# Cross attention written out without loops, and the values stored by head, partition and tile

**Profiler page.** The page is one execution under the profiler, slowest core; times in us unless marked ns, Lnnn a source line. Parts: engine busy times, 40 slices in busy tenths (PEclk is TensorE's granted clock), DMA queues, the critical chain, the costliest instruction groups (busy, mean ns, idle before and its releaser), DMA issues. The chain is left out here.

```text
span 2976.7 us, 69151 instructions
## 1 busy us (share of the span) xinstructions
PE 2459.9 (83%) x22697; PEld 1389.6 (47%) x22704; DVE 2450.4 (82%) x5476; ACT 2163.7 (73%) x2732; POOL 641.2 (22%) x1514
## 2 busy tenths in 40 slices
PE   5999997989999577887888878878788788876997
PEld 2333333344444245554555545545455455543775
DVE  5888887866666589999999999999999999957334
ACT  5777774123333379999989989999999999964432
POOL 0000000012222233332333323323333233210000
PEclk9999998799999779999989989999999999987999
DMA  6000000123434579999999999999999999971001
GB/s 188 2 2 2 1 2 2 50 68 105 120 107 110 110 138 171 169 179 167 169 166 183 176 162 178 188 165 170 174 178 177 162 177 185 189 184 39 1 0 49
DMA packets 1114611, 354.65 MB, mean 119 GB/s; under 512 B 1074842, under 2 KB 1088906, under 8 KB 1114276
## 3 DMA queue, kind: packets, MB, share of 16 engines
q1 hardware_dynamic: 1114276, 350.69, 62.3%
HBM read 75.03 MB, written 39.90 MB: 39 GB/s over the span
## 5 line engine op out<-in xcount | busy, mean ns | idle before, releaser
L1260 DVE TENSOR_SCALAR_CACHE_REDUCE p_sc<-p_ps_s 128x1000 f32<-128x1000 f32 x1344 | 1515.8, 1195 | 76.8 <-PE p_ps_s L1161 44.5
L1237 ACT ACTIVATE p_e<-p_sc,p_bias,q_scales 128x3072 uint16<-128x3072 f32 x448 | 1291.4, 2883 | 110.6 <-POOL p_bias L1113 102.1
L1161 PE MATMUL p_ps_s<-p_kT,p_qs 96*128 96x500 bf16 x2688 | 863.6, 405 | 305.8 <-DVE p_sc L1260 285.1
L1189 PEld LDWEIGHTS p_ps_o<-p_vh,p_et 128*128 128x128 f16 (+1 forms) x10528 | 472.9, 98 | 375.5 <-issue 68.3
L1189 PE MATMUL p_ps_o<-p_vh,p_et 128*128 128x32 f16 (+1 forms) x10528 | 478.0, 178 | 26.5 <-DMA p_et<-p_e 18.3
L1161 PEld LDWEIGHTS p_ps_s<-p_kT,p_qs 96*128 96x128 bf16 x2688 | 164.1, 100 | 432.7 <-DVE p_sc L1260 380.7
L1172 PE MATMUL p_ps_t<-identb,p_e 128*128 128x128 bf16 x3360 | 283.0, 231 | 5.5 <-ACT p_et L1220 3.0
L783 POOL TENSOR_TENSOR p_kd<-p_kd,p_part 125x512 f32<-125x512 f32 x48 | 55.6, 1158 | 900.5 <-ACT p_part L835 900.5
L489 PE MATMUL p_ps_u<-p_pair,p_w 128*64 128x448 f32 x896 | 216.1, 581 | 21.7 <-DVE p_pair L320 18.2
L320 DVE TENSOR_SCALAR p_pair<-p_hn,p_hb 128x112 f32<-128x112 f32 x1120 | 218.3, 275 | 4.3 <-issue 2.9
L835 ACT ACTIVATE p_part<-p_kd 125x512 bf16<-125x512 f32 x48 | 30.3, 632 | 255.5 <-DVE p_kd L896 255.5
(11 more groups left out here) (180 smaller groups left out, 2857.5 us busy)
## 6 DMA issues: line engine op xcount, KB each, us to landing
k_parts_T<-p_kTs SPq DMA_DIRECT2D x96, 187.5 KB, 5.6
p_kT<-k_parts_T SPq DMA_DIRECT2D x96, 187.5 KB, 3.3
p_ctxT<-in_ctxT SPq DMA_DIRECT2D x24, 500.0 KB, 4.1
v_rows<-p_vf SPq DMA_DIRECT2D x48, 250.0 KB
p_vf<-v_rows SPq DMA_DIRECT2D x48, 192.0 KB, 3.3
p_et<-p_e SPq DMA_TRANSPOSE x448, 5.3
p_qs<-q_ints_T SPq DMA_DIRECT2D x48, 112.0 KB, 2.5
p_xa<-in_x SPq DMA_DIRECT2D x4, 896.0 KB, 9.6
```

The costliest lines, as they stand in the source:

```text
L1161: ins = pe.matmul(ps_s[:, g % 2, b, 0:MW], qs[:, h % 2, t * P:(t + 1) * P], kT[:, h % 2, g * GW + b * MW:g * GW + (b + 1) * MW], start=Tru ...
L1189: ins = pe.matmul(ps_o[:, h % 2, t * HD:(t + 1) * HD], et[0:rows, par, j, :].bitcast(FP16), vh[0:rows, h % 2, j * HD:(j + 1) * HD], start= ...
L1237: act.activation(e[:, par, lo:hi], sc[:, par, lo:hi], ACT.Exp, bias=bias[:, par:par + 1], scale=sq[:].rearrange("p h t -> p (h t)")[:, ds( ...
L1260: dve.tensor_scalar(sc[:, par, g * GW:(g + 1) * GW].rearrange("p (b n) -> p b n", b=GB), ps_s[:, g % 2, :, 0:MW], 1.0, None, ALU.mult, ALU ...
```

**Old kernel.**

| | before |
|---|---|
| median of 3 executions | 2979.07 us |
| profiled execution | 2978.51 us, span 2976.7 us |
| instructions | 69151 |
| busy: PE, DVE, ACT, POOL | 83%, 82%, 73%, 22% of the span |
| packets on the data queue | 1114276, 350.69 MB, 62.3% of 16 engines |
| packets under 512 bytes | 1074842 |
| instruction queues | 2.42 MB and 1.53 MB |

**Reference program.**

```python
q = (x @ Wq + bq).reshape(1, B * N, H, hd)
kv = (cond @ Wkv + bkv).reshape(1, -1, 2, H, hd)
k, v = (kv[:, :, 0], kv[:, :, 1])
...
q = _fq_sym(q, axis=-1)
k = _fq_sym(k, axis=-1)
v = _fq_sym(v, axis=2)
attn = jnp.einsum('bhqd,bhkd->bhqk', q, k)
attn = jax.nn.softmax(attn.astype(jnp.float32), axis=-1)
attn = _fq_unsigned(attn, axis=-1)
out = jnp.einsum('bhqk,bhkd->bhqd', attn, v)
out = jnp.transpose(out, (0, 2, 1, 3)).reshape(B, N, C)
return out @ Wp + bp
```

**Modification.** In the attention stage the programs of all engines are written out for the 224 steps: no loop, waits against constants, and the semaphore increments `held_sp`, `held_pool`, `held_act` are gone. SyncE's program of the key stage is written out as well. The values in HBM are now laid out by head, partition and tile, so a head's load of a group of 12 tiles is one run of 1,536 bytes in each partition. The store of a tile of values is cut into two transfers where the partitions of the new layout start again at 0, and each row is written as 16 pieces of 128 bytes.

```diff
@@ key stage, SyncE @@
             def store_v(ch, half):
                 for sub in range(2):
-                    sp.wait_ge(s["vf"], 2 * ch + sub + 1)
-                    sp.dma_start(v_dram[ds((2 * ch + sub) * KT, KT), :], vf[:, 2 * half + sub, :])\
-                      .then_inc(s_vst[2 * half + sub], 16)
+                    j, r = 2 * ch + sub, 2 * half + sub
+                    sp.wait_ge(s["vf"], j + 1)
+                    first = j * KT
+                    turn = min(P - first % P, KT - 1)
+                    for lo, hi in ((0, turn), (turn, KT)):
+                        p, i = (first + lo) % P, (first + lo) // P
+                        sp.dma_start(v_dram[:, p:p + hi - lo, i, :].rearrange("h p d -> p h d"),
+                                     vf[lo:hi, r, :].rearrange("p (h d) -> p h d", h=H)).then_inc(s_vst[r], 16)
...
-            with sp.Fori(1, NCH // 2 - 1) as k:
+            for k in range(1, NCH // 2 - 1):
...
-                sp.wait_ge(s_vst[r], 16 * NKT // R)
+                sp.wait_ge(s_vst[r], 32 * NKT // R)
@@ key stage, VectorE @@
                 if quotient[0] is not None:
-                    dve.wait_ge(s_vst[r], 16 * quotient[0])
+                    dve.wait_ge(s_vst[r], 32 * quotient[0])
                 dve.tensor_tensor(vf[:, r, :], ps_v[:, r % 2, :], bv[:], ALU.add).then_inc(s["vf"], 1)
@@ cross attention @@
-        s = {n: sem("s_" + n) for n in "nsq pad qk copy top bias exp T eva pv den rden on norm vf vn vr held_sp held_pool held_act".split()}
+        s = {n: sem("s_" + n) for n in "nsq pad qk copy top bias exp T eva pv den rden on norm vf vn vr".split()}
...
-        def never(n, least):
-
-            return isinstance(n, int) and n < least
-
-        def all_heads(eng, head):
-
-            head(0, 0)
-            with eng.Fori(0, H // 2 - 1) as k:
-                head(k, 1)
-                head(k + 1, 0)
-            head(H // 2 - 1, 1)
-
-        def each_step(eng, step):
-
-            def head(k, hp):
-                h = 2 * k + hp
-                for t in range(RT):
-                    step(RT * h + t, t, hp, k, RT // 2 * h + t // 2)
-            all_heads(eng, head)
-
-        def last_head(hp, k):
-
-            return isinstance(k, int) and 2 * k + hp == H - 1
+        def each_step(step):
+
+            for n in range(H * RT):
+                step(n, n // RT, n % RT)
 
         @block.sync
             def fly(n, flight, par):
 
                 sp.wait_ge(s["exp"], NEXP * n + part_of(carried(flight)[-1]) + 1)
-                sp.sem_inc(s["held_sp"], 1)
-                if not never(n, 2):
+                if n >= 2:
                     sp.wait_ge(s["pv"], NB * (n - 2) + ORDER.index(carried(flight)[-1]) + 1)
-                sp.sem_inc(s["held_sp"], 1)
                 lo, hi = FLIGHTS[flight]
                 sp.dma_start_transpose(et[:, par, lo:hi, :], e[:, par, lo * P:hi * P]).then_inc(s_fly[par][flight], 16)
 
@@ -1023,19 +1007,16 @@
 
                 if lo == 0:
                     later(sp, s["vr"], VPARTS * h)
-                    sp.sem_inc(s["held_sp"], 1)
                 full = min(hi, TILES - 1)
-                sp.dma_start(vf[:, lo * HD:full * HD].rearrange("p (j d) -> p j d", d=HD),
-                             v_dram[lo * P:full * P, :].rearrange("(j p) d -> p j d", p=P)[:, :, ds(h * HD, HD)])\
+                sp.dma_start(vf[:, lo * HD:full * HD].rearrange("p (j d) -> p j d", d=HD), v_dram[h, :, lo:full, :])\
                   .then_inc(s["vf"], 16)
                 if hi == TILES:
-                    sp.dma_start(vf[0:REST, full * HD:hi * HD], v_dram[full * P:KEYS, ds(h * HD, HD)]).then_inc(s["vf"], 16)
+                    sp.dma_start(vf[0:REST, full * HD:hi * HD], v_dram[h, 0:REST, full, :]).then_inc(s["vf"], 16)
 
...
-            def step(n, t, hp, k, n2):
+            def step(n, h, t):
                 for flight in range(len(FLIGHTS)):
-                    fly(n, flight, t % 2)
-                if t < len(LOADS) and not last_head(hp, k):
+                    fly(n, flight, n % 2)
+                if t < len(LOADS) and h < H - 1:
                     for piece in LOADS[t]:
-                        load(2 * k + hp + 1, 1 - hp, piece)
-                if t < len(ahead[1]) and last_head(hp, k):
+                        load(h + 1, 1 - h % 2, piece)
+                if t < len(ahead[1]) and h == H - 1:
                     out, src = ahead[1][t]
                     sp.dma_start(out, src).then_inc(ahead[2], 16)
 
             sp.wait_ge(s["pad"], 2)
             for piece in range(PIECES):
                 load(0, 0, (piece + len(VCUTS) - 1) % PIECES)
-            each_step(sp, step)
+            each_step(step)
@@ cross attention, GpSimd (values, highest, total, scale in the same way) @@
             def highest(n, par):
 
-                if not never(n, 2):
+                if n >= 2:
                     pool.wait_ge(s["exp"], NEXP * (n - 2) + 1)
-                    pool.sem_inc(s["held_pool"], 1)
                 for i in range(SG // 2):
                     last = 2 * i + 2 >= SG
                     pool.wait_ge(s["copy"], SG * n + (SG if last else 2 * i + 3))
                     if i > 0:
                         pool.wait_ge(s["top"], LINKS * n + i)
-                    pool.sem_inc(s["held_pool"], 1)
                     at = 2 * i + 1
...
@@ cross attention, ScalarE @@
-            def step(n, t, hp, k, n2):
-                par = t % 2
+            def step(n, h, t):
+                par, hp = n % 2, h % 2
                 for part in range(NEXP):
                     if part == 0:
                         act.wait_ge(s["bias"], n + 1)
-                    if not never(n, 2):
+                    if n >= 2:
                         if part == 0:
                             act.wait_ge(s["T"], NT * (n - 2) + NT)
                         for flight in range(len(FLIGHTS)):
                             if part_of(carried(flight)[0]) == part:
-                                act.wait_ge(s_fly[par][flight], 16 * n2)
-                    act.sem_inc(s["held_act"], 1)
+                                act.wait_ge(s_fly[par][flight], 16 * (n // 2))
                     lo, hi = CUTS[part] * P, min(CUTS[part + 1] * P, KEYS)
                     act.activation(e[:, par, lo:hi], sc[:, par, lo:hi], ACT.Exp, bias=bias[:, par:par + 1],
                                    scale=sq[:].rearrange("p h t -> p (h t)")[:, ds(n, 1)],
                                    accum_out=sums[:, hp, t * NEXP + part:t * NEXP + part + 1]).then_inc(s["exp"], 1)
-                    if part == EVAC_PART and not never(n, 1):
+                    if part == EVAC_PART and n >= 1:
                         evac(n - 1, 1 - par)
 
             act.wait_ge(s["pad"], 1)
-            each_step(act, step)
+            each_step(step)
@@ -1269,22 +1245,22 @@
                 else:
                     dve.wait_ge(s["pv"], NB * RT * (h + 1))
                     dve.wait_ge(s["rden"], h + 1)
-                    if not never(h, 1):
+                    if h >= 1:
                         dve.wait_ge(s["norm"], h)
                     dve.tensor_tensor(on[:], ps_o[:, hp, 0:RT * HD].rearrange("p (t d) -> p t d", d=HD),
                                       rden[:].unsqueeze(2).broadcast_to([P, RT, HD]), ALU.mult).then_inc(s["on"], 1)
 
-            def step(n, t, hp, k, n2):
-                par = t % 2
+            def step(n, h, t):
+                par = n % 2
                 for g in range(SG):
-                    if not (last_head(hp, k) and t == RT - 1):
+                    if n < H * RT - 1:
                         copies(n + 1, g, 1 - par)
-                if t in NORM[1:3] and not never(2 * k + hp, 1):
-                    normalise(2 * k + hp - 1, 1 - hp, NORM.index(t) - 1)
+                if t in NORM[1:3] and h >= 1:
+                    normalise(h - 1, 1 - h % 2, NORM.index(t) - 1)
 
             for g in range(SG):
                 copies(0, g, 0)
-            each_step(dve, step)
+            each_step(step)
             for part in range(2):
@@ the tensor in HBM @@
-    v_dram = nc.dram_tensor("v_rows", (KEYS, D), F32, kind="Internal").ap()
+    v_dram = nc.dram_tensor("v_rows", (H, P, TILES, HD), F32, kind="Internal").ap()
```

More of the change, by code:

```diff
@@ L1080, in values @@
                 pool.wait_ge(s["vn"], VPARTS * h + piece + 1)
-                if piece == 0 and not never(h, 2):
+                if piece == 0 and h >= 2:
                     pool.wait_ge(s["pv"], NB * RT * (h - 1))
-                pool.sem_inc(s["held_pool"], 1)
                 pool.tensor_scalar(vh[:, hp, lo * HD:hi * HD], vf[:, lo * HD:hi * HD], MAGIC, MAGIC, ALU.add, ALU.subtract)\
@@ L1129, in scale @@
                     .then_inc(s["norm"], 1)
-            def step(n, t, hp, k, n2):
[L1132 to L1136, removed]
+            def step(n, h, t):
+                if t == NORM[0] and h >= 1:
+                    total(h - 1, 1 - h % 2)
+                if t == NORM[3] and h >= 1:
```

(8 more changed lines are left out.)

**Effect.** The edit cost 2.5% of the run time.

The changed kernel takes 3057.8 us (median of four executions, 3051.68 to 3060.18) against 2980.47 us before (median of four as well, 2963.89 to 2984.08): a ratio of 1.0254, with a 95% interval of 1.0204 to 1.0304. It is slower by 77 us, where 2941 us had been forecast.

A forecast was written before the change was run, and what follows sets the result against it. The prediction took VectorE to set the pace in the attention stage and TensorE to hold the key stage. From 2979 us it took 43 us won and added 5 us for the stores: 2941 us, range 2908 to 2990.

The forecast's parts named there:

- 43 us won in the attention stage: Attention stage: 22 us from loop turns, 6 us from slow matmuls behind them, 15 us from less waiting for TensorE.
- second term: Key stage: stores of values as 2,000 pieces of 128 bytes a tile were put at 5 us of delay.
- what a piece costs: Key stage stores: 24 ns a packet, 48 tiles adding 144 us of the 16 engines, taken up at some 75% busy.
- The forecast's own rival: Key stage: written 128-byte pieces cost 60 ns or more, 2 us a tile longer, 3032 us; chance of slower 0.17.
- the loop turns: Attention stage: VectorE loses up to 4.1 us at each of six loop turns; writing loops out wins 22 us.
- another 6 us: Attention stage: slow matmuls behind each loop turn cost VectorE perhaps 1 us each time, 6 us in all.
- relief of the queue: Attention stage: fewer value-load packets and no SyncE turns make transposes less late, cutting VectorE's waits for TensorE by 15 us.

**Why the prediction was wrong.**

The forecast was 2941 us, made of 43 us won in the attention stage and 5 us lost in the key stage, through its stores of the values. The step that failed is that second term: it came out at 105.4 us (97.9 us in the key stage and 7.5 us in the passage behind it). The first came out at 27.4 us, and the kernel took 3057.8 us against 2980.47 us.

**The main cause.** The new store of the values writes each tile of 125 partitions in two transfers whose partition counts are set by where the new layout wraps (3j and 125 - 3j for tiles 1 to 41). The DMA view shows such a store running at 85, 170 or 340 pieces per us at 10%, 21% and 41% of the engines' time, rates that fit one, two and four engines, and 13 of the 96 counts are primes from 17 to 113, each with one of the 13 stretches at the slowest rate behind it. SyncE's issue stood still for up to 22.1 us, its round of two tiles went from 16 us to 20 or 21 us, the stores of the keys behind it were issued late, ScalarE waited 80.3 us for them and TensorE 101.2 us for ScalarE (15.1 us in before). Of the stage's 97.9 us, 20.5 us are longer matmuls of TensorE, whose clock was granted at 0.90 in the mean instead of 0.99; the rest is its idle time. With the same pieces cut so that each transfer had a multiple of 16 partitions, or at most 16, the kernel took 2946.93 us: 111 us less. In a kernel that stores rows of 2 KB, a cut at 113 rows took 3116.86 us and a cut at 112 rows 2943.58 us.

The Trainium skill, in "DMA: Bandwidth & Descriptors", section "Why a DMA increments its semaphore by 16 and not by 1", states that a transfer runs on the largest k up to 16 that divides the slowest dimension of both of its patterns, and on the lowest-numbered k engines. By that rule 113 partitions go to one engine and 112 to 16. The traces agree as far as they can: the store's slow rates are 85 pieces per us and two and four times that, 113 rows of 2 KB moved at 12 to 13 rows per us, and one row fewer made the kernel 173 us faster. Which engines carry a transfer is in no trace here.

With that rule of the Trainium skill and the measured rate an estimate can be made of what the first engine has to carry. A piece takes 11.7 ns at the slowest rate (1 / 85 per us). Dealt out by the largest divisor up to 16, the 96 transfers put 333 us of pieces on the first engine; dealt out evenly they would put 70 us.

The loss does not come evenly. At the slowest rate 113 partitions need 113 x 16 x 11.7 ns = 21 us, and the issue behind them stood for 21.8 us, more than a round of 16 us can hide.

**Step: what a piece costs.** The prediction took 24 ns a packet over 16 engines, and put the danger in a written 128-byte piece of 60 ns. The piece was never the trouble: the pieces took 16 ns each of the engines' busy time, less than assumed, and with the same pieces in even cuts the key stage took 379 us. What failed is the division by 16: it spread each store over all the engines. A share of DMA time, 40% in the key stage of before, is a mean over 16 engines and does not say how many of them move a given transfer; headroom in that number is no headroom for a transfer that runs on one engine. The forecast's own rival, the key stage longer by 2 us a tile with 3032 us in all, had the right place and size (97.9 us / 48 is 2.0 us a tile), and that was luck, for it had the wrong reason: it named a queue held by pieces of 60 ns, and they took 16 ns, with the queue at 50% over the stage.

**Step: the loop turns.** The claim was that VectorE loses up to 4.1 us at each of six turns of its loop, 22 us in all, and another 6 us because TensorE works at the lower clock after its pause. The turns held: the waits without a visible cause went from 22.0 us to none. The 6 us did not come from where they were looked for. In the ten copies behind each of the six turns VectorE had waited 2.8 us for TensorE in all, and over the whole stage its waits for TensorE were 44.5 us before and are 43.0 us after. What else was won came mostly at the start of the stage, where VectorE's waits for ScalarE's exponential fell from 9.2 to 3.0 us. GpSimd's first instruction of the stage, on the maxima, came 10.7 us behind the first score copy in before, and 3.6 us behind it in the changed kernel; why it came late was not tried. So the score copies take 27.4 us less from first to last, and that this is close to 22 plus 6 is luck. With the layout put back and only the programs written out the kernel took 2949.35 us, 31 us under before. The Trainium skill, in "Runtime: NRT & Kernel Launch", section "Instruction fetch mechanics", says that prefetch is sequential, and that a taken branch to a page that isn't loaded stalls until it is fetched. The trace agrees as far as it can show this: the waits are there with the loop and gone without it, and no record shows the fetch itself.

**Step: relief of the queue.** Another 15 us were expected from fewer value packets beside the transposes. Nothing came. TensorE's waits for late transposes did vanish (9.1 us between 1300 and 2400 us before, none after), and they vanished as well in the kernel that had the old layout and loads and only its programs written out. So the loops and not the packets had made the transposes late. But VectorE's waits for TensorE stayed, 23.2 us before and 23.6 us after. They go with another thing. Laid over the records of TensorE's clock, 36 of the 42 waits of the changed kernel touch a stretch at 0.50 of full speed and the other six begin within 0.6 us of its end; of the 40 of before it is 32 and seven. Such stretches make up 12 to 13% of that time. One of them (columns: window, length, then busy us and instructions of PE, PEld, DVE, ACT, POOL, clock, DMA share, GB/s), with the full-speed stretch ahead of it:

```profile
1690.00:1702.00 12.00, 9.77 (x139) 6.32 (x137) 11.98 (x21) 11.98 (x10) 5.54 (x14) 1.00 0.98 165
1703.00:1709.00 6.00, 5.73 (x53) 3.62 (x54) 4.66 (x9) 5.88 (x5) 2.52 (x6) 0.50 1.00 161
```

In the first, at 1.00 (2.4 GHz), TensorE is busy 81% of the time and VectorE does not wait. In the second, at 0.50 (1.2 GHz), TensorE is busy 96%, a pair of score matmuls takes 1.02 us instead of 0.60, and VectorE stands 1.3 of 6 us. A wait "for TensorE" was read as a wait for what TensorE waits for; by these records it was TensorE itself, at the lower clock. What makes the clock fall in these stretches, with TensorE busy at 81% ahead of them, was not tried.

**What to carry to other kernels.**

Choose the partition count of each DMA transfer like a size of a tile: stores cut into 113 and 12 rows instead of 112 and 13 cost 173 us in a kernel of 2950 us; where a layout wraps, cut at multiples of 16 and not at the wrap alone. An issuing engine whose issue instruction lasts microseconds while the DMA share is low is the sign of it. Writing a loop out is worth its turns, here 3.4 to 4.1 us each on the engine that sets the pace. It can be had without the change of layout: with the programs alone written out the kernel took 2949.35 us.

**What the runs showed of the hardware.**

- A store whose number of partitions is a prime above 16 ran at 85 pieces of 128 bytes per us, or 12 to 13 rows of 2 KB: the rate of a single DMA engine, if that is what carries it. The record of one such piece lasts 19 ns and they come 11.7 ns apart, so they overlap, and the share reads as 10% of 16 engines rather than 6%.
- The engine that issues a DMA can stand in the issue instruction for as long as earlier transfers take to drain: 21.8 us behind a store of 113 partitions, 22.1 us at most, with 883 ns the median.
- A store of 125 whole rows ran at some 60 rows of 2 KB per us in before, five times the 12 to 13 of the store of 113 rows. It did not matter there, since two tiles then need 4 us of a round of 16 us, and cutting it at 112 rows brought nothing that could be measured (2943.58 us in one run against 2949.35 us, a spread of 14 us).
